# Score chunks of four heads multiplied two at a time in row groups of 64, with another order of banks, exponentials and weight remainders

### What is the reference?

```python
# B=16 batches, S=256 queries, S2=77 keys, D=256, H=16 heads of DK=16; float32
def xattn(h, ctx, mask):                       # once per layer, twice in all
    q, k, v = split(h @ Wq.T + bq), split(ctx @ Wk.T + bk), split(ctx @ Wv.T + bv)
    scores = einsum('bhqd,bhkd->bhqk', q, k)
    scores = where(mask == 0, -1e9, scores) / 4
    return einsum('bhqk,bhkd->bhqd', softmax(scores), v).merge() @ Wo.T + bo

x = x + tanh(g) * xattn(layernorm(x), ctx, mask0)     # layer 0
x = x + tanh(g) * experts(layernorm(x))               # 8 experts, top 2, F = 1024
x = x + tanh(g) * xattn(layernorm(x), ctx, mask1)     # layer 1
x = x + tanh(g) * fourier(layernorm(x))               # 256x256 product
```

### What does the change do?

The chunks are laid anew: in each half, chunks 0 and 1 hold key columns of the first heads only (partitions 0 to 63), chunks 2 and 3 those of the last heads only (partitions 64 to 127), and a fifth chunk, called the rest, holds the columns 256 to 359 that remain. The two rest chunks of a batch make group 0 and are computed as before. The other four chunks of a half are computed over 64 partitions each, one of the lower and one of the upper partitions in turn, into different banks, after their mask products, which now come first. Groups 1 to 4 lie across pairs of banks (4 and 5, 6 and 7, 2 and 3, 4 and 5), which they share in time with the maxima products and the weighted values; the waits and the order of TensorE, ScalarE and VectorE follow from that. VectorE computes the low halves of groups 0 and 1 ahead of the residual, and those of groups 3 and 4 ahead of the maxima.

```diff
--- before.py
+++ after.py
@@ -47,9 +47,11 @@
 GP = 2 * H // 4
 ROWS = HC * S2
 ROUTE = 5
-CHUNKS = (0, P, 2 * P, 3 * P, ROWS - P)
+REST = 4
+CHUNKS = (0, P, ROWS - 2 * P, ROWS - P, (ROWS - P) // 2)
 NCH = len(CHUNKS)
 GS = KC * NCH // 2
+GROUPS = (((0, REST), (1, REST)), ((0, 0), (0, 1)), ((0, 2), (0, 3)), ((1, 0), (1, 1)), ((1, 2), (1, 3)))
 NW = 8
 PASSES = ((0, 0), (0, 1), (1, 0))
 POOL_LOW = ()
@@ -70,13 +72,13 @@
 
 def head_pieces():
 
-    done, found = 0, []
+    found = []
     for j, start in enumerate(CHUNKS):
+        first, end = (2 * P, ROWS - 2 * P) if j == REST else (start, start + P)
         for hh in range(HC):
-            r0, r1 = max(start, done, hh * S2), min(start + P, (hh + 1) * S2)
+            r0, r1 = max(first, hh * S2), min(end, (hh + 1) * S2)
             if r0 < r1:
                 found.append((j, hh, r0 - start, r0 - hh * S2, r1 - r0))
-        done = start + P
     return found
 
 
@@ -172,9 +174,10 @@
         def sem(name):
             return ctx.enter_context(nc.semaphore(name))
 
-        bank = [ctx.enter_context(nc.psum_tensor(f"bank{i}", [P, 512], F32)) for i in range(8)]
+        banks = [ctx.enter_context(nc.psum_tensor(f"bank{i}", [P, 2, 512], F32)) for i in range(4)]
+        bank = [banks[i // 2][:, i % 2] for i in range(8)]
         b_t, b_proj, b_small = bank[0], bank[1], bank[2]
-        b_s, b_top, b_pv = bank[3:5], bank[5], bank[6:8]
+        b_top, b_pv = bank[5], bank[6:8]
         b_f = bank[3:6]
 
 
@@ -456,6 +459,18 @@
             return (src[0:S2].rearrange("p (b h d) -> p b h d", b=2, h=H),
                     vall[:, b0:b0 + 2, 0], vall[:, b0:b0 + 2, 1])
 
+        def score_place(g, j):
+
+            if g == 0:
+                return bank[3][:, j * S:(j + 1) * S]
+            return banks[(0, 2, 3, 1, 2)[g]][:, j, 0:S]
+
+        def score_group(g):
+
+            if g == 0:
+                return bank[3].rearrange("p (j n) -> p j n", j=2)
+            return banks[(0, 2, 3, 1, 2)[g]][:, :, 0:S]
+
         def low_done(b, g):
 
             mine = [k for k in range(GS) if (k in POOL_LOW) == (g in POOL_LOW)]
@@ -793,8 +808,10 @@
                 if not (isinstance(b.n, int) and b.n < 1):
                     act.wait_ge(s.weighted_values, b.n * GS + (g + 1 - GS))
                 slot = (b.par + g) % 2
-                act.activation(pr32[:, slot], b_s[slot][:], ACT.Exp, scale=ROOT)
-                act.activation(pr[:, g, 0], b_s[slot][:], ACT.Exp, scale=ROOT).then_inc(s.weights, 1)
+                act.activation(pr32[:, slot].rearrange("p (j n) -> p j n", j=2), score_group(g),
+                               ACT.Exp, scale=ROOT)
+                act.activation(pr[:, g, 0].rearrange("p (j n) -> p j n", j=2), score_group(g),
+                               ACT.Exp, scale=ROOT).then_inc(s.weights, 1)
 
             def bulk_high(layer, n):
 
@@ -828,14 +845,15 @@
 
             def step(b, front, tail, pre, ld):
                 nx, pv = b.after(1), b.after(-1)
+                expo(b, 0)
                 if tail:
                     a_hi(pv)
-                expo(b, 0)
                 expo(b, 1)
+                expo(b, 2)
                 if front:
                     h_hi(nx)
-                expo(b, 2)
                 expo(b, 3)
+                expo(b, 4)
                 if front:
                     q_hi(nx)
                 if tail:
@@ -844,7 +862,6 @@
                     v_spread(nx, 0)
                 if tail:
                     tail_out(pv)
-                expo(b, 4)
                 if pre:
                     h_norm(b.after(2))
                 if front:
@@ -1181,9 +1198,9 @@
                 if pre and b.layer == 0:
                     mask_flags(b.after(2))
                 w_low(b, 0)
+                w_low(b, 1)
                 if tail:
                     residual(pv)
-                w_low(b, 1)
                 w_low(b, 2)
                 if b.layer == 0 and not (isinstance(b.i, int) and b.i < 2):
                     place(b.after(-2))
@@ -1191,21 +1208,19 @@
                     renorm(pv)
                 if pre:
                     pre_stats(b.after(2))
+                w_low(b, 3)
+                w_low(b, 4)
                 if front:
-                    q_low(nx)
                     maxima(nx, 0)
                     maxima(nx, 1)
+                    q_low(nx)
                     maxima(nx, 2)
                     maxima(nx, 3)
-                w_low(b, 3)
-                if front:
-                    maxima(nx, 4)
                 if pre:
                     pre_norm(b.after(2))
                 if front:
+                    maxima(nx, 4)
                     maxima(nx, 5)
-                w_low(b, 4)
-                if front:
                     maxima(nx, 6)
                     maxima(nx, 7)
                 if tail:
@@ -1511,33 +1526,51 @@
                                         bm[:, t], identb[:])
                 last.then_inc(s.mask_turned, 1)
 
-            def scores(b, g):
-
-                def keys(j):
-                    c, start = (2 * g + j) // NCH, CHUNKS[(2 * g + j) % NCH]
+            def score_keys(b, ki, c, chunk):
+
+                flat = kbd[:, b.par, ki, c].rearrange("p h k -> p (h k)")[:, CHUNKS[chunk]:CHUNKS[chunk] + P]
+                return flat if chunk == REST else flat[chunk // 2 * 64:chunk // 2 * 64 + 64]
+
+            def masked(g, j, start):
+
+                c, chunk = GROUPS[g][j]
+                first = c * ROWS + CHUNKS[chunk]
+                keys = mhead[:].rearrange("p h k -> p (h k)")[:, first:first + P]
+                return pe.matmul(score_place(g, j), keys, mrhs[:], start=start, stop=not start)
+
+            def scores_rest(b):
+
+                pe.wait_ge(s.queries_low, b.n + 1)
+                pe.wait_ge(s_kbd[b.par], 16 * HC * (b.half + 1))
+                for j in range(2):
+                    c = GROUPS[0][j][0]
                     for n, (ki, qi) in enumerate(PASSES):
-                        pe.matmul(b_s[(b.par + g) % 2][:, j * S:(j + 1) * S],
-                                  kbd[:, b.par, ki, c].rearrange("p h k -> p (h k)")[:, start:start + P],
-                                  qT[:, b.par, qi, c], start=n == 0, stop=False)
-
-                def masked(j):
-                    c, start = (2 * g + j) // NCH, CHUNKS[(2 * g + j) % NCH]
-                    return pe.matmul(b_s[(b.par + g) % 2][:, j * S:(j + 1) * S],
-                                     mhead[:].rearrange("p h k -> p (h k)")[
-                                         :, c * ROWS + start:c * ROWS + start + P],
-                                     mrhs[:], start=False, stop=True)
-
-                if g == 0:
-                    pe.wait_ge(s.queries_low, b.n + 1)
-                    pe.wait_ge(s_kbd[b.par], 16 * HC * (b.half + 1))
-                if g >= 2:
-                    pe.wait_ge(s.weights, b.n * GS + (g - 1))
+                        pe.matmul(score_place(0, j), score_keys(b, ki, c, REST), qT[:, b.par, qi, c],
+                                  start=n == 0, stop=False)
+                    if j == 0:
+                        pe.wait_ge(s.mask_ready, b.n + 1)
+                    last = masked(0, j, False)
+                last.then_inc(s.scores, 1)
+
+            def scores(b, c):
+
+                g = 1 + 2 * c
+                if c == 0:
+                    if isinstance(b.i, int) and b.i == 0:
+                        pe.wait_ge(s.bulk_low, NU * (b.layer + 1))
+                else:
+                    pe.wait_ge(s.weights, b.n * GS + 2)
                 for j in range(2):
-                    keys(j)
-                    if g == 0 and j == 0:
-                        pe.wait_ge(s.mask_ready, b.n + 1)
-                    last = masked(j)
-                last.then_inc(s.scores, 1)
+                    for u in range(2):
+                        masked(g + u, j, True)
+                for j in range(2):
+                    for n, (ki, qi) in enumerate(PASSES):
+                        for u in range(2):
+                            rows64 = slice(u * 64, (u + 1) * 64)
+                            last = pe.matmul(score_place(g + u, j), score_keys(b, ki, c, 2 * u + j),
+                                             qT[rows64, b.par, qi, c], start=False, stop=n == 2)
+                            if j == 1 and n == 2:
+                                last.then_inc(s.scores, 1)
 
             def spread(b, c):
 
@@ -1551,18 +1584,15 @@
                 if g == 0:
                     if not (isinstance(b.n, int) and b.n < 1):
                         pe.wait_ge(s.attended, b.n)
-                    pe.wait_ge(s.values_spread, KC * b.n + 1)
-                    if isinstance(b.i, int) and b.i == 0:
-                        pe.wait_ge(s.bulk_low, NU * (b.layer + 1))
+                    pe.wait_ge(s.values_spread, KC * b.n + 2)
+                    pe.wait_ge(s.weights, b.n * GS + 3)
```

(33 more changed lines are left out.)

### What does the profiler show before the change?

One profiled execution on the slowest core, in us unless ns is written; L12 is line 12 of the kernel. 1 busy time (PEld: TensorE's weight loads), 2 busy tenths in 40 slices (PEclk: granted clock), 3 DMA queues, 4 the chain that ended last, 5 costly groups with the idle time before them and its releaser, 6 DMA issues.

```text
span 1260.1 us, 35134 instructions
## 1 busy us (share of the span) xinstructions
PE 1164.1 (92%) x11815; PEld 971.4 (77%) x11816; DVE 888.0 (70%) x2695; ACT 569.5 (45%) x1187; POOL 265.3 (21%) x374
## 2 busy tenths in 40 slices
PE   5899999997699998999998999999998999999996
PEld 3688888886588886887886878888876778877774
DVE  4688888896475764856756667676566888878773
ACT  4566666674232422324224242422234666665653
POOL 6034444444200000000000000000013344434410
PEclk9999999998799999999998999999999999999998
DMA  9644444445340221211212222100013232222210
GB/s 283 207 139 154 148 150 148 147 157 193 122 151 29 73 88 40 84 62 64 96 39 69 83 68 84 43 30 30 25 56 86 67 93 82 85 79 84 92 38 18
DMA packets 82735, 119.34 MB, mean 95 GB/s; under 512 B 27325, under 2 KB 52557, under 8 KB 80588
## 3 DMA queue, kind: packets, MB, share of 16 engines
q1 hardware_dynamic: 64172, 60.32, 15.4%
q0 software_dynamic: 12848, 49.05, 12.0%
q10 hardware_dynamic: 5616, 8.78, 1.9%
HBM read 63.81 MB, written 47.58 MB: 88 GB/s over the span
## 4 chain that ended last, share of the span: by engine, by line
PE 77%; DVE 9%; issue 6%; ACT 3%; SPq 2%; ACTq 2%; DMA 1%; POOL 0%; DVEq 0%; POOLq 0%
PE bank L1758 27%; PE bank L1771 14%; PE bank L1585 7%; PE bank L1519 6%; PE bank L1441 5%; PE bank L1572 3%; PE bank L1461 3%; PE bank L1502 3%; PE bank L1504 2%; PE bank L1525 2%; PE bank L1596 1%; PE bank L1583 1%; PE bank L1487 1%; PE bank L1545 1%; DVE bm L1081 1%
## 5 line engine op out<-in xcount | busy, mean ns | idle before, releaser
L1758 PE MATMUL bank<-tiles,we 128*128 128x256 f16 (+1 forms) x3744 | 396.8, 260 | 11.8 <-issue 10.9
L1758 PEld LDWEIGHTS bank<-tiles,we 128*128 128x128 f16 x3744 | 326.8, 99 | 55.6 <-issue 21.7
L935 ACT ACTIVATE tiles<-bank 128x256 f32<-128x256 f32 (+1 forms) x312 | 109.2, 353 | 344.7 <-PE bank L1758 325.4
L1771 PE MATMUL bank<-we,tiles 128*128 128x256 f16 x1608 | 226.1, 275 | 19.2 <-DVE tiles L1372 18.2
L1368 DVE SCALAR_TENSOR_TENSOR tiles<-bank,tiles 128x256 f32<-128x256 f32 (+1 forms) x312 | 120.0, 385 | 172.0 <-ACT tiles L935 168.8
L1771 PEld LDWEIGHTS bank<-we,tiles 128*128 128x128 f16 x1608 | 148.9, 98 | 57.3 <-DVE tiles L1372 32.2
L1519 PE MATMUL bank<-qT,kbd 128*128 128x256 f16 x960 | 150.2, 274 | 2.9 <-issue 2.0
L1081 DVE TENSOR_REDUCE bm<-bank 128x4 bf16<-128x308 f32 x256 | 116.5, 473 | 23.1 <-PE bank L1504 14.7
L1374 DVE TENSOR_TENSOR tiles<-tiles 128x256 f16<-128x256 f32 (+1 forms) x312 | 121.1, 388 | 12.0 <-DVE tiles L1372 1.7
L471 DVE TENSOR_TENSOR pr<-pr 128x512 f16<-128x512 f32 x160 | 108.2, 681 | 18.5 <-ACT pr L797 15.6
L1519 PEld LDWEIGHTS bank<-qT,kbd 128*128 128x128 f16 x960 | 92.1, 98 | 20.1 <-issue 3.3
(11 more groups left out here) (197 smaller groups left out, 1655.3 us busy)
## 6 DMA issues: line engine op xcount, KB each, us to landing
expert_out<-zeros SPq DMA_DIRECT2D x16, 896.0 KB
wes<-in_guT POOLq DMA_DIRECT2D x9, 1024.0 KB, 5.2
tiles<-expert_in SPq DMA_DIRECT2D x29, 256.0 KB, 2.6
pr<-in_guT POOLq DMA_DIRECT2D x7, 1024.0 KB, 5.1
yg<-in_dnT POOLq DMA_DIRECT2D x7, 1024.0 KB, 6.7
expert_out<-tiles ACTq DMA_DIRECT2D x28, 256.0 KB, 2.0
expert_in<-zeros POOLq DMA_DIRECT2D x8, 640.0 KB, 12.5
xin<-in_x SPq DMA_DIRECT2D x16, 256.0 KB
```

The costliest lines, as they stand in the source:

```text
L935: act.activation(ge[:, fc % 2, 0:n * P], bank[1 + fc % 3][:, 0:n * P], ACT.Gelu, scale=INV).then_inc(s.gelu, 1)
L1758: last = pe.matmul(bank[1 + fc % 3][:, half * S:half * S + w * P], gate_up[:, par, c, i, col:col + P], xT[:, j, c, 0:w * P], start=n == 0, ...
L1771: last = pe.matmul(bank[4 + t][:, 0:D], act16[:, fc % 4, i, t * P:(t + 1) * P], we[:, par, 2, j, fc * D:(fc + 1) * D], start=fc == 0 and n ...
```

### What were the times without the change?

| what | value |
|---|---|
| measured time, median of 3 | 1261.32 us (1259.43 to 1262.37) |
| profiled execution, its own time | 1261.72 us |
| span of its trace | 1260.1 us |
| TensorE busy | 1164.1 us (92%) |
| VectorE busy | 888.0 us (70%) |
| ScalarE busy | 569.5 us (45%) |
| granted TensorE clock, mean | 0.977 |

### What was expected?

TensorE was taken to bound both layers: 1.3 us saved in each of 32 steps, 42 us, bounds it at 1219 us. Counting 0.6 us kept per step in layer 0 and 1.0 in layer 1, 26 us, gave 1235 us, range 1216 to 1262.

### What happened to the run time?

Change in run time: +0.57%.

| kernel | median | runs | ratio to before, 95% interval |
|---|---|---|---|
| before | 1261.38 us | 10 | |
| after | 1268.31 us | 10 | 1.0057 [1.0043, 1.0071] |

The account below looks back on a forecast made before the run.

Parts of the forecast that it names:

- TensorE sets the pace: Both attention layers: TensorE, busy 98.2 and 97.3 of 100 us, sets the step time, with VectorE following at 88.6 and 80.4.
- Two 64-deep matmuls run side by side: Score passes of each step: 24 of 30 run in pairs, saving 12 x 0.11 = 1.3 us of TensorE.
- VectorE's work stays: Layer 0 step: VectorE stays busy 14.6 us, so a 15.2 us step leaves 0.6 us for gaps between operations.
- The waits for later maxima and shared banks: Next batch's maxima and shared banks add waits; 0.6 us per step kept in layer 0, 1.0 in layer 1.
- The way to the other side: 64-deep matmuls don't overlap, or later maxima delay VectorE: 0.4 us more per step, 1274 us; slower by over 0.2%: 0.12.

### Why was the prediction wrong?

The forecast was 1235 us with a range of 1216 to 1262 us; measured were 1268.31 us, 0.57% slower than before. The main cause lies ahead of the residual (VectorE's addition of the projected attention to x), which came later in every step, measured from ScalarE's copy of the turned mask: 0.32 us later in layer 1 (5.37 us where it was 5.05) and 0.52 in layer 0 (5.36 where it was 4.84). The new order puts six score chunks instead of four ahead of the output projection. Two more chunks are 0.88 us of TensorE, and the pairs among the six save 0.45. In layer 0 the larger part, 0.29 us, is ScalarE's: it takes the first exponential ahead of the attention that the projection needs. The other half of what the pairs save on TensorE falls between the residual and the first row maximum, a stretch that lasts 5.7 us in both kernels, since VectorE is not done sooner.

Three runs show the parts. With ScalarE's copy of the attention first again, the residual of layer 0 came 5.07 us after the mask and a step took 16.18 us, as in the kernel before (16.19). With that, one low half of the weights put behind the residual, and the first block of four chunks put behind the projection, it came after 4.69 us in layer 0 and 4.99 in layer 1; moving that low half alone left it at 5.36 and 5.37. With two low halves taken out of the stretch behind the residual, and TensorE's weighted values moved to match, that stretch fell from 5.69 us to 5.22 and 5.06. That the count of chunks alone makes up the 0.32 us of layer 1 is argued from these; a run with four chunks ahead of the projection was not made.

- **TensorE sets the pace, it is busy 98 us of 100, so a step loses what TensorE saves.** This is the step that failed. A busy share doesn't tell whether another engine is just as late. In layer 0 the chain of the kernel before itself left TensorE at 193.42 us and came back to it at 199.95, and ran through VectorE between. In layer 1 it did stay on TensorE from the residual to the first maximum, but VectorE had no time to give: after the change the chain ran through VectorE (2.6 us) and GpSimd (1.3 us) there, and the stretch lasted 5.69 us where it had lasted 5.66. With all passes 128 deep again in the changed kernel, TensorE had 0.45 us more to do in each of two blocks per step, 29 us in all, and the kernel took 1278.86 us, only 10.6 us more. The block ahead of the residual cost 0.15 us in layer 0 and 0.43 in layer 1, the block behind it 0.04 in both.
- **Two 64-deep matmuls run side by side, 1.3 us saved per step.** The mechanism was right and the term was too large: 2 x 0.45 = 0.9 us. The six pairs of a block start 0.11 us apart, but the first one starts 0.21 us after the full-depth matmul ahead of it and the next full-depth one 0.20 us after the last pair, where full-depth ones follow at 0.11.
- **VectorE's work stays, its 0.6 us of room per step limits the gain.** VectorE did limit the gain, but not because it was full: it was busy 85.5 us of 100 in layer 0 and 76.5 in layer 1, less than before. What counts is how much of its work lies between the residual and the first maximum. Before, these were two low halves (0.68 us each) and the low half of the queries (0.66 us), after it three low halves: the same 2.0 us. With the low half of group 1 back in it as well, it was 6.29 and 6.05 us and the kernel 1286.33 us; with two low halves out of it and the weighted values moved to match, 5.22 and 5.06 us and 1257.3 us.
- **The waits for later maxima and shared banks, charged 0.7 us a step in layer 0 and 0.3 in layer 1.** They were counted against the wrong stretch. The stretch of the maxima did not grow (5.54 to 5.45 us in layer 0, 6.56 to 6.54 in layer 1). The count of chunks ahead of the projection, visible in the diff, was not made.
- **The way to the other side, 1274 us if the maxima came later.** The side was right and the 0.4 us per step near the 0.31 and 0.32 us measured, but that was luck: it came from the late residual and not from the maxima.

The low half of group 1 ahead of the residual was a gain of 18 us, for VectorE had been waiting there for the projection. Without it the change would have lost 25 us and not 7.

That VectorE does not profit later from having less to do shows in the timeline of the kernel after, in layer 1:

```profile
1122.14 0.86 DVE L1098 TENSOR_REDUCE bm<-bank 128x4 bf16<-128x308 f32 x2
...
1122.38 1.03 PE L1615 MATMUL bank<-mf,h2T 128*128 128x256 f32 x4
...
1124.22 0.46 PE L1602 MATMUL bank<-vbd,pr 128*128 128x51 f16 x12
...
1124.99 0.86 DVE L1098 TENSOR_REDUCE bm<-bank 128x4 bf16<-128x308 f32 x2 [1.98 <-PE bank L1519]
```

VectorE waits 1.98 us for the seventh maxima product, which TensorE runs behind the Fourier product (L1615) and the weighted values of group 4 (L1602). In the kernel before the wait at this place was 0.78 us, and a low half of 0.68 us was done just ahead of it. From the first maximum on, then, it is mostly TensorE's order that sets the time.

By the residuals in the traces, fifteen distances in layer 0 took 3.7 us more than before (246.7 and 243.0 us) and fifteen in layer 1 took 5.1 us more (262.3 and 257.2); 0.8 of these stand in the very last one, at a granted clock of 0.79 where it was 0.89. Between the layers 2.6 us came back (679.8 and 682.4), which was not traced further. That fewer chunks ahead of the projection could be had without starving ScalarE was not tried.

### What carries over to other kernels?

When engines hand work round a loop, split one turn of the loop at its hand-offs and ask in each stretch whose instructions lie end to end; a faster engine only helps in the stretches that it ends. Count what a new order puts ahead of the instruction that the next engine waits for, in time and not in instructions: here four of six chunks ran as pairs and saved 0.45 us, and the two chunks more that stood there cost 0.88. An order that spans two engines has to be undone on both: with the low halves put back on VectorE alone the kernel lost 49.5 us, with TensorE's weighted values put back too it gained 11.0. And compare the same steps in two traces: here the time to the first residual and the last distance between residuals differed by 2 to 3 us from trace to trace and hid what the steps between them show.

### What did the runs show of the hardware?

- Matmuls of 64 partitions in the two halves of the array, to different banks, ran as pairs 0.11 us apart with 256 columns, as fast per pair as one of 128 partitions; the two of a pair started 2 to 5 ns apart. The way into such a block took 0.21 us from start to start and the way out 0.20, against 0.11 between matmuls of one depth, so a block of twelve saved 0.45 us of 1.32. The Trainium skill, in "TensorEngine Tiling (Array Packing)", section "Gotcha 1: PSUM Pressure", says that different row tiles cannot use the same PSUM bank at the same time; the change keeps to that, and no run here tried one bank.
- Twelve 64-deep weight loads fitted under the six pairs: their busy time was 0.55 us under matmuls of 0.83 us.
- In the kernel with the low halves put back on VectorE alone, TensorE stood still twice in a step of layer 0, for 1.1 us and 2.3 us later for 0.5 us, and the mean granted clock there was 0.90, between the levels of 1.2 and 2.4 GHz. In layer 1 it stood still once for 1.1 us in a step, otherwise for 0.4 us at most, and the granted clock stayed at 1.00.
